# Reordering the queues of a quantised product and a factor layer: ctx scale, GpSimd pauses, rank sums

**Trace summary.** How to read it: one execution, slowest core, us unless ns; L and a number is a source line. 1 busy time by engine, 2 the same in 40 slices (tenths; PEclk the granted TensorE clock), 3 DMA queues, 4 the chain that set the end, 5 groups by cost and what they waited for, 6 DMA issues and landing times.

```text
span 222.6 us, 2191 instructions; the slowest of 8 cores (219.6 to 222.6 us)
## 1 busy us (share of the span) xinstructions
PE 119.1 (54%) x714; PEld 86.2 (39%) x714; DVE 177.0 (80%) x220; ACT 153.8 (69%) x229; POOL 89.5 (40%) x54
## 2 busy tenths in 40 slices
PE   5400033363330000000599569998869498799995
PEld 2000023252220000000484127754456387788884
DVE  0348798989999799977979999998999999861111
ACT  2499999899999944996099998889956092530000
POOL 1000079967800000999600009994679922000000
PEclk9999999999999999999999999999999799999999
DMA  4999999999999999999999975529960000121111
GB/s 132 236 312 331 347 352 339 339 359 333 344 349 347 340 356 343 347 300 303 347 324 340 342 271 188 190 106 289 284 266 27 25 4 19 50 70 46 53 47 50
DMA packets 9232, 52.59 MB, mean 236 GB/s; under 512 B 1026, under 2 KB 3074, under 8 KB 3076
## 3 DMA queue, kind: packets, MB, share of 16 engines
q1 hardware_dynamic: 9220, 52.44, 70.5%
HBM read 50.34 MB, written 2.10 MB: 236 GB/s over the span
## 4 chain that ended last, share of the span: by engine, by line
DVE 37%; PE 22%; DMA 21%; issue 8%; ACT 7%; SPq 3%; ACTq 1%; DVEq 0%
PE ps_f L821 17%; DMA stage<-x_rest 15%; DVE cmx L536 7%; DMA wq<-c_rest 6%; DVE sqm L541 6%; DVE wq L577 4%; DVE ctxo L572 4%; DVE f_lo L666 3%; DVE xo L641 3%; PE ps_t L719 2%; DVE f_lo L698 2%; PE ps_att L748 2%; ACT f_hi L422 2%; ACT ps_att L433 2%; DVE xnT L560 2%
## 5 line engine op out<-in xcount | busy, mean ns | idle before, releaser
L719 PE MATMUL ps_t<-ident,nbuf 128*128 128x128 f32 x128 | 24.9, 359 | 44.5 <-POOL nbuf L366 22.4
L821 PE MATMUL ps_f<-f_hi,xnT 128*128 128x256 f16 x256 | 43.5, 274 | 4.5 <-DVE f_lo L698 3.0
L719 PEld LDWEIGHTS ps_t<-ident,nbuf 128*128 128x128 f32 x128 | 20.4, 187 | 50.7 <-POOL nbuf L366 28.9
L821 PE MATMUL ps_f<-f_lo,xnT 128*128 128x256 f16 x128 | 35.2, 275 | 0.0
L541 DVE TENSOR_REDUCE sqm<-ps_att 128x1 f32<-128x1024 f32 x22 | 26.3, 1218 | 7.5 <-ACT ps_att L433 7.5
L748 PE MATMUL ps_att<-wq,xqT 128*128 128x512 bf16 x112 | 26.1, 380 | 5.1 <-DVE wq L577 5.1
L821 PEld LDWEIGHTS ps_f<-f_hi,xnT 128*128 128x128 f16 x256 | 25.3, 99 | 8.2 <-issue 5.2
L740 PE MATMUL ps_t<-ident,sc 128*128 128x128 f32 x4 | 1.5, 374 | 43.9 <-DVE sc L628 24.5
L388 POOL TENSOR_TENSOR xnT<-xnT,dscr 128x1024 f32<-128x1024 f32 x6 | 14.2, 2363 | 24.3 <-ACT dscr L446 24.3
L366 POOL TENSOR_SCALAR nbuf<-xo,ra,ta 128x1024 f32<-128x1024 f32 x8 | 9.5, 1194 | 31.0 <-DVE ta L618 27.6
L706 DVE SCALAR_TENSOR_TENSOR xo<-ps_f,sc,xo 128x256 f32<-128x256 f32 x16 | 7.7, 481 | 17.5 <-PE ps_f L821 17.5
(11 more groups left out here) (125 smaller groups left out, 324.9 us busy)
## 6 DMA issues: line engine op xcount, KB each, us to landing
stage<-x_rest SPq DMA_DIRECT2D x9, 1024.0 KB, 21.1
stage<-fac SPq DMA_DIRECT2D x8, 1024.0 KB, 17.5
stage<-c_rest SPq DMA_DIRECT2D x7, 1024.0 KB, 13.6
ctxo<-fac SPq DMA_DIRECT2D x6, 1024.0 KB, 7.9
wq<-c_rest SPq DMA_DIRECT2D x5, 1024.0 KB, 13.6
xo<-x_own SPq DMA_DIRECT2D x4, 1024.0 KB, 12.1
ctxo<-c_own SPq DMA_DIRECT2D x4, 1024.0 KB, 26.5
wq<-x_rest SPq DMA_DIRECT2D x3, 1024.0 KB, 33.3
```

Of the source, the lines that this page charges most:

```text
L719: last = pe.transpose(dst[:, k * P:(k + 1) * P], src[:, k * P:(k + 1) * P], ident[:, :])
L821: last = pe.matmul(dst, nT[:, t, s, k * P:(k + 1) * P], ff[:, cb, k, :], start=(k == 0 and i == 0), stop=(k == KT - 1 and i == len(parts) ...
```

**Starting point.**

- median of 3 runs: 227.43 us (226.28 to 231.7)
- the profiled execution, its own time: 224.4 us
- its span on the slowest core: 222.6 us (cores 219.6 to 222.6)
- VectorE busy: 177.0 us, 80%
- ScalarE busy: 153.8 us, 69%
- TensorE matmul busy: 119.1 us, 54%
- GpSimd busy: 89.5 us, 40%
- mean DMA: 236 GB/s over the span, 50.34 MB read
- chain that ended last, by engine: VectorE 37%, TensorE 22%, DMA 21%, issue 8%, ScalarE 7%

**Task.**

```python
def _fp8_quant_dequant(v):
    scale = 448.0 / jnp.maximum(jnp.max(jnp.abs(v)), 1e-12)      # one scale for the whole array
    return jnp.clip(v * scale, -448.0, 448.0).astype(jnp.float8_e4m3fn).astype(jnp.float32) / scale

# x, ctx: (4, 1024, 1024); mask: (4, 1, 1024); factors: (8, 1024, 1024); bias: (1024,)
att = jnp.einsum('bmk,bkn->bmn', _fp8_quant_dequant(_layernorm(x)), _fp8_quant_dequant(ctx)) + mask
x = x + att
mixed = jnp.einsum('btd,rde->bte', _layernorm(x), factors) / math.sqrt(8) + bias
return x + mixed
```

**Change tried.** Ctx scale: the last ctx unit is loaded as two halves and its maximum taken in two; the spread and scale come before tile x4 is rounded; the first ctx tile is scaled by VectorE into a free buffer while ScalarE makes its offset from the unscaled tile. GpSimd has waits (`way`) on VectorE's work: on the low part of the first factors (`way.1`) and on the last x tile (`way.9`). Unit 7 is summed wholly by GpSimd; units 14 and 15 wholly by VectorE; of units 8 to 13 GpSimd does the first halving, the second of 8 to 11 and the third of all. The second half's sums are written to one place (in `dscr`) and taken in two pieces where there were three. TensorE's sum of unit 2 goes ahead of ctx chunk 2, and that of unit 3 is cut in two around product 3. The last eight products change their order.

```diff
+Q_DIRECT = [('c', 0)]
-PIECES = [[(0, 4), (4, 4)], [(0, 2), (2, 4), (6, 2)]]
+PIECES = [[(0, 4), (4, 4)], [(0, 4), (4, 4)]]
 VECTOR_ORDER (from the last ctx unit; before, the part up to less.x4 was in code:)
-    ctx.15 ctop round.x4 cscale less.x4 alpha
-    round.c0 less.c0 round.c1 less.c1 ... round.c7 less.c7 ranks.4 add.0 add.1 add.2 inverse.0 ranks.5 inverse.1
-    ranks.6 low.0 inverse.2 ranks.7 low.1 add.3 ftop.0 add.4 inverse.3 low.2 inverse.4 fscale.0 add.5
-    flow.00 flow.01 round.x7 low.3 less.x7 inverse.5 add.6 result.00 twos.8 result.01 low.4 inverse.6
-    add.7 twos.9 low.5 twos.10 inverse.7 result.02 twos.11 twos.12 low.6 twos.13 twos.14 result.03
-    twos.15 low.7 ftop.1 result.04 fscale.1 result.05 flow.10 flow.11 result.06 flow.12 result.07
-    result.10 ... result.17
+    ctx.15 ctx.16 ctop.0 cscale.0 lift.c0 round.x4 alpha.0 less.x4
+    round.c0 round.c1 less.c0 ... less.c6 less.c7 add.0 add.1 add.2 inverse.0 ranks.4 inverse.1 add.3 low.0 ranks.5
+    inverse.2 low.1 ranks.6 inverse.3 low.2 ftop.0 add.4 fscale.0 add.5 flow.00 flow.01 round.x7 inverse.4 inverse.5
+    low.3 less.x7 twos.13 add.6 low.4 result.00 inverse.6 add.7 result.01 ranks.14 inverse.7 low.5 result.02 ranks.15
+    low.6 result.03 result.04 twos.12 low.7 ftop.1 fscale.1 result.05 flow.10 flow.11 result.07 result.06
+    result.15 result.13 result.11 result.10 result.16 result.14 result.17 result.12
 POOL_ORDER
-    (x0 to x3) round.x5 less.x5 fours.8 fours.9 round.x6 less.x6 fours.10 fours.11 fours.12 fours.13 fours.14
-    bias.0 bias.1 bias.2 fours.15 bias.3 bias.4 bias.5 bias.6 bias.7
+    (x0 to x3) round.x5 fours.7 less.x5 fours.8 fours.9 twos.7 round.x6 ones.7 less.x6 fours.10 fours.11 fours.12
+    way.1 fours.13 way.9 bias.0 twos.8 bias.1 twos.9 twos.10 bias.2 bias.3 ones.10 ones.9 twos.11 ones.11 ones.8
+    bias.4 ones.13 ones.12 bias.5 bias.6 bias.7 way.2 way.3
 TENSOR_ORDER
-    ranks.0 ranks.1 chunk.0 chunk.1 third.0 chunk.2 ... third.7 ranks.2 product.3 turn.0 ranks.3 turn.1 product.4
+    suma.0 sumb.0 suma.1 sumb.1 third.0 chunk.0 chunk.1 third.1 third.2 suma.2 sumb.2 chunk.2 ... third.7
+    suma.3 product.3 turn.0 sumb.3 turn.1 product.4
 ...
+                    if (w, u) == ('c', C_UNITS - 1):
+                        sp.dma_start(ring_slot(i)[:, 0:D], src[:, 0:D]).then_inc(st_in[ring_of(i)], 16)
+                        sp.dma_start(ring_slot(i)[:, D:2 * D], src[:, D:2 * D]).then_inc(c_last, 16)
 ...
+            def add_twos(f):                                   # GpSimd
+                po.wait_ge(f_pooled, FOURS.index(f) + 1)
+                s = f_slot(f)[0]
+                po.tensor_tensor(s[:, 0:2 * BW], s[:, 0:2 * BW], s[:, 2 * BW:4 * BW], ALU.add).then_inc(f_twos_pool, 1)
+            def add_ones(f):                                   # GpSimd; VectorE has the same pair
+                po.wait_ge(*twos_done(f))
+                s = f_slot(f)[0]
+                for free in unit_free(f):
+                    po.wait_ge(*free)
+                po.tensor_tensor(unit_sum(f), s[:, 0:BW], s[:, BW:2 * BW], ALU.add).then_inc(f_whole, 1)
+            def give_way(what):
+                if what < sum(NP):
+                    po.wait_ge(flo_done, what + 1)
+                else:
+                    po.wait_ge(*q_done(QSEQ.index(Q_DVE[-1])))
 ...
+            def lift(m):
+                y, _, _ = quantised(m)
+                dve.wait_ge(xnt_done, TB)
+                dve.tensor_scalar(y, c_tile(QSEQ[m][1])[0], col(SW), None, ALU.mult).then_inc(d_direct, 1)
```

More of the change, by code:

```diff
@@ L61 @@
 Q_FLOOR_ACT = [q for q in Q_POOL if q not in Q_FLOOR_POOL]
-PIECES = [[(0, 4), (4, 4)], [(0, 2), (2, 4), (6, 2)]]
+Q_DIRECT = [('c', 0)]
+Q_ACT = [q for q in QSEQ if q not in Q_DIRECT]
+PIECES = [[(0, 4), (4, 4)], [(0, 4), (4, 4)]]
 NP = [len(p) for p in PIECES]
 PE_F = PIECES[0][0][1]
[L73 to L76, removed]
 SCALAR_ORDER = """
[L78 to L83, removed]
+    sum.0 sum.1 dev.0 dev.1 sum.2 sum.3 dev.2 sum.4 dev.3 dev.4 sum.5 dev.5 sum.6 sum.7 dev.6 sum.8 dev.7 dev.8
+    sd.0 sum.9 dev.9 sum.10 dev.10 sum.11 dev.11 sum.12 sum.13 dev.12 dev.13 sum.14 dev.14 sum.15 sum.16 sum.17
+    dev.15 sum.18 sum.19 dev.16 dev.17 dev.18 dev.19 sum.20 sum.21 dev.20 sum.22 dev.21 sum.23 dev.22 sum.24
+    sum.25 dev.23 sum.26 dev.24 sum.27 dev.25 dev.26 dev.27 sum.28 sum.29 dev.28 dev.29 sum.30 sum.31 dev.30
+    dev.31 sroot.0 scale.x0 offset.x0 scale.x1 scale.x2 offset.x1 above.x1 floor.x1 offset.x2 scale.x3 offset.x3
+    above.x2 floor.x2 above.x3 floor.x3 scale.x4 offset.x4 offset.c0 scale.c1 scale.c2 offset.c1 offset.c2
+    scale.c3 scale.c4 scale.c5 offset.c3 offset.c4 scale.c6 offset.c5 offset.c6 scale.c7 scale.x5 offset.c7
+    scale.x6 offset.x5 offset.x6 above.x5 floor.x5 scale.x7 above.x6 square.0 square.1 norm.0 floor.x6 high.0
+    norm.1 square.2 high.1 bound.00 norm.2 square.3 high.2 bound.01 norm.3 offset.x7 fhigh.00 fhigh.01 square.4
+    square.5 high.3 norm.4 norm.5 high.4 square.6 norm.6 high.5 square.7 high.6 norm.7 bound.10 high.7 bound.11
+    fhigh.10 fhigh.11
@@ L91 @@
-    twos.15 low.7 ftop.1 result.04 fscale.1 result.05 flow.10 flow.11 result.06 flow.12 result.07
-    result.10 result.11 result.12 result.13 result.14 result.15 result.16 result.17
+    keep.0 peak.0 keep.1 peak.1 peak.2 peak.3 peak.4 ctx.0 peak.5 peak.6 root.0 peak.7 peak.8 take.0 peak.9
+    peak.10 take.1 peak.11 ctx.1 take.2 ctx.2 peak.12 peak.13 take.3 peak.14 take.4 peak.15 peak.16 ctx.3
+    peak.17 peak.18 peak.19 take.5 peak.20 take.6 peak.21 peak.22 ctx.4 take.7 peak.23 peak.24 peak.25 ctx.5
@@ new lines @@
+    peak.26 peak.27 peak.28 peak.29 ctx.6 peak.30 peak.31 xtop.0 xmax.0 xscale.0 ctx.7 ctx.8 ctx.9 ctx.10 ctx.11
+    ctx.12 ctx.13 ctx.14 ctx.15 ctx.16 ctop.0 cscale.0 lift.c0 round.x4 alpha.0 less.x4 round.c0 round.c1
+    less.c0 round.c2 less.c1 less.c2 round.c3 round.c4 less.c3 round.c5 less.c4 less.c5 round.c6 round.c7
+    less.c6 less.c7 add.0 add.1 add.2 inverse.0 ranks.4 inverse.1 add.3 low.0 ranks.5 inverse.2 low.1 ranks.6
+    inverse.3 low.2 ftop.0 add.4 fscale.0 add.5 flow.00 flow.01 round.x7 inverse.4 inverse.5 low.3 less.x7
@@ L93 @@
+    twos.13 add.6 low.4 result.00 inverse.6 add.7 result.01 ranks.14 inverse.7 low.5 result.02 ranks.15 low.6
+    result.03 result.04 twos.12 low.7 ftop.1 fscale.1 result.05 flow.10 flow.11 result.07 result.06 result.15
+    result.13 result.11 result.10 result.16 result.14 result.17 result.12
 """
 POOL_ORDER = """
-    round.x5 less.x5 fours.8 fours.9 round.x6 less.x6 fours.10 fours.11 fours.12 fours.13 fours.14
-    bias.0 bias.1 bias.2 fours.15 bias.3 bias.4 bias.5 bias.6 bias.7
+    xn.0 xn.1 xn.2 mask.0 xn.3 mask.1 xn.4 mask.2 xn.5 xn.6 mask.3 mask.4 xn.7 mask.5 mask.6 mask.7 floor.x0
@@ L97 @@
+    round.x0 less.x0 round.x1 less.x1 round.x2 round.x3 less.x2 less.x3 round.x5 fours.7 less.x5 fours.8 fours.9
+    twos.7 round.x6 ones.7 less.x6 fours.10 fours.11 fours.12 way.1 fours.13 way.9 bias.0 twos.8 bias.1 twos.9
+    twos.10 bias.2 bias.3 ones.10 ones.9 twos.11 ones.11 ones.8 bias.4 ones.13 ones.12 bias.5 bias.6 bias.7
+    way.2 way.3
 """
 TENSOR_ORDER = """
-    ranks.0 ranks.1 chunk.0 chunk.1 third.0 chunk.2 third.1 chunk.3 third.2 chunk.4 third.3 chunk.5
-    third.4 chunk.6 third.5 chunk.7 third.6 third.7 ranks.2 product.3 turn.0 ranks.3 turn.1 product.4
@@ L101 @@
-    turn.2 product.5 fmax.0 product.6 turn.3 second.00 turn.4 second.01 product.7 turn.5 second.02
-    second.03 turn.6 second.04 turn.7 second.05 fmax.1 second.06 second.07 second.10 second.11 second.12
-    second.13 second.14 second.15 second.16 second.17
+    maskrow.0 biasrow.0 xnt.0 xnt.1 xnt.2 xnt.3 xnt.4 xnt.5 xnt.6 xnt.7 xspread.0 cspread.0 suma.0 sumb.0 suma.1
+    sumb.1 third.0 chunk.0 chunk.1 third.1 third.2 suma.2 sumb.2 chunk.2 third.3 chunk.3 third.4 chunk.4 third.5
+    chunk.5 chunk.6 third.6 chunk.7 third.7 suma.3 product.3 turn.0 sumb.3 turn.1 product.4 turn.2 product.5
@@ L104 @@
+    fmax.0 product.6 turn.3 second.00 second.01 turn.4 product.7 turn.5 second.02 second.03 turn.6 second.04
+    turn.7 second.05 fmax.1 second.07 second.06 second.15 second.13 second.11 second.10 second.16 second.14
+    second.17 second.12
 """
@@ L110, with at @@
 FFN_SEQ = [tuple(int(d) for d in w.split('.')[1]) for w in TENSOR_ORDER.split() if w.startswith('second')]
+def at(order, kinds):
+    return [w for w in order.split() if w.split('.')[0] in kinds]
+SUMS_PE = [int(w.split('.')[1]) for w in at(TENSOR_ORDER, ('sumb',))]
+INNERMOST = [int(w.split('.')[1]) for w in at(VECTOR_ORDER, ('ranks',))]
+SUMS_DVE = [int(w.split('.')[1]) for w in at(VECTOR_ORDER, ('ranks', 'ones'))]
+SUMS_POOL = [int(w.split('.')[1]) for w in at(POOL_ORDER, ('ones',))]
+FOURS = [int(w.split('.')[1]) for w in at(POOL_ORDER, ('fours',))]
+TWOS_DVE = [int(w.split('.')[1]) for w in at(VECTOR_ORDER, ('twos',))]
+TWOS_POOL = [int(w.split('.')[1]) for w in at(POOL_ORDER, ('twos',))]
 def run_order(order, steps):
```

(104 more changed lines are left out.)

140 lines of the change are left out of this document (72 added, 68 removed).

**Estimate beforehand.** Loads bound the kernel up to the last ctx unit, VectorE to about 198 us, then TensorE for the last 21. Ctx scale 1.5 plus 7 of VectorE's freed 9 us makes 8.5 off 227.4: 219.0 us, range 213.5 to 225.5.

**Outcome.** New time over old: 0.9467, so faster.

The changed kernel takes 214.67 us (median of 4 runs, 214.01 to 215.76) against 228.94 us of the kernel before beside it (median of 4, 226.28 to 231.7): ratio 0.9467, 95% interval 0.9387 to 0.9548. The ratio leaves out the kernel before's two slow executions (over 230 us); against the other two, 226.9 us in the mean, the change takes 12.1 us off (10.3 to 13.9). The profiled execution took 214.91 us, with a span of 213.1 us on its slowest core (210.0 to 213.1).

What follows compares the result with a forecast made beforehand.

Steps and rivals of the forecast that it cites:

- the gain of the late stretches: From 133 us to the second half's start: 7 of the 9 us that VectorE frees were counted as gain.
- the ctx scale's share: Around the ctx maximum and first ctx tile: a shorter path to the scale, counted as 1.5 us saved.
- VectorE bounds the kernel from the last ctx unit to 198 us: From 133 to 198 us VectorE is the limit, busy 62.0 of 65 us; TensorE 56.2, GpSimd 40.8.
- the 9 us that VectorE frees: From 133 us on: VectorE's demand falls from 62.0 to about 53 us, through moved work (net 5) and shorter slow passes.
- two level engines wait for each other: Before the second half: VectorE needs about 53 us and TensorE about 52.6, so only 7 of 9 us arrive.
- The pauses and GpSimd's emptier middle save half of 7.7 us of slow VectorE passes: From 133 us on: six VectorE passes beside GpSimd take some 7.7 us too much; about half should be saved.
- The prediction's way to a slower kernel: GpSimd's added halvings (about 10 us) finish late, collide with VectorE's and delay the second half's maximum: about 230 us; slower 0.05.
- halving the last maximum: At the last ctx unit: taking its maximum in two halves takes about 1.1 of 2.28 us off the path.
- The scaling pass on VectorE: At the first ctx tile: the new scaling pass on VectorE costs up to 1.2 us.
- TensorE's 3.62 us sum moved into idle time brings product 3 nearly 2 us forward: TensorE's sum of unit 2, 3.62 us, goes into its idle time before 133 us; product 3 starts nearly 2 us sooner.

**Why the prediction was right, and in which term it was not.**

The forecast was 219.0 us (213.5 to 225.5), faster; measured were 214.67 us, and 12.1 us less than before where 8.5 were forecast. Direction and bottleneck were right; the gain of the late stretches was sized too small, single prices inside the sum were wrong, and the ctx scale's share came out right by luck.

The main cause of the outcome: the second-half factor sums left VectorE for GpSimd, and GpSimd's pauses made that harmless. Neither is worth more than a trace without the other. With the sums shared out as before but the pauses kept the kernel took 224.75 us (ratio to the kernel before 0.994); with the new sums but no pauses it took 227.47 us (1.0078); the pauses put alone into the kernel before gave 226.13 us (1.0017); both together 0.9467 (214.67 us).

- VectorE bounds the kernel from the last ctx unit to 198 us: right. With the sums shared out as before, its 16 halvings took 14.3 us instead of 1.4 (less two reduces of 2.28), and the stretch before the second half grew from 28.3 to 37.3 us.
- Of the 9 us that VectorE frees, 7 reach the start of the second half, because two level engines wait for each other: this is the mis-sized term, above all in the 9. In the two late stretches, from the last quantised ctx tile to the last low part of the factors, VectorE's busy time fell from 62.0 to 50.2 us, by 11.8, and their length from 64.5 to 54.6, by 9.9. The engines were not level: TensorE had 52.0 us to do there, and in a window of 28.8 us over the second of them it was busy 28.6 and VectorE 25.7. TensorE had become the limit of that stretch.
- The pauses and GpSimd's emptier middle save half of 7.7 us of slow VectorE passes: the step fails as it was put. The pauses saved nothing measurable of the old arrangement (226.13 us, ratio 1.0017, 0.9977 to 1.0058). The slow low part (3.17 us) that the price rested on was that of the slowest core; four of the eight cores had it at 1.28 to 1.30. Most of the 7.7 us (4.9 on that core) lay in VectorE's own halvings and went whole, because the halvings went: 16 of them took 13.0 to 13.7 us over the cores before, the two that stayed take 1.4. That is most of why VectorE freed more than the sum had.
- What the pauses did was not in the sum: they prevent a wait that the change itself would have made. Without them one pass of VectorE, the low part of four factor units, stood for 15.0 us instead of 1.3, until GpSimd's queue of added halvings and bias passes left its first gap of 0.08 us. It did so on 38 of 48 cores by their spans (223.6 to 225.9 us; the other ten 212.2 to 215.3), and one such core sets the time. The wait itself, and so the need for the pauses, is shown; why it comes and goes is not. With only the pause behind the last x tile left, GpSimd stopped sooner and the pass took 3.4 to 4.1 us (215.94 us in all). The prediction's way to a slower kernel named added GpSimd work that collides with VectorE, at 230 us; without the pauses that is what happened, at 227.5, on another pass than the one named.
- Ctx scale, 1.5 us, 1.1 of them from halving the last maximum: the total was met (24.9 to 23.3 us from the ctx maximum to the last ctx tile), but by luck. The halved unit's maximum was not earlier (107.0 to 107.4 us halved, and 109.2 in the profile of the changed kernel, against 106.9 to 107.4 whole). With tile x4 rounded behind the scale the first ctx tile was rounded only 0.6 us sooner behind the maximum. The other 1.0 us was not in the sum: in the ctx tiles' passes VectorE no longer takes the two passes of one tile in a row, so they start 1.14 us apart instead of 1.14 and 1.25 in turn, over eight tiles; this is read from the timelines and was not tried alone. The scaling pass on VectorE cost 0.75 us, not 1.2. The Trainium skill, "VectorE: DVE Perf Modes", section "The perf-mode tier table", has an fp32 tensor_scalar in SBUF in the 2x mode and a tensor_tensor in the 1x mode (1227 and 2293 ns for 2048 elements). The trace agrees in direction: 0.75 us beside 1.22 for a two-tensor pass of 1024, a factor of 1.6.
- TensorE's 3.62 us sum moved into idle time brings product 3 nearly 2 us forward: put back, it lengthened its stretch by 0.6 us and the kernel took 213.5 us (ratio 0.9431), not slower than with the change. TensorE was not the limit there.

Not settled: the pause behind the last x tile was not taken out with the other kept, and the new order of the last products and the two pieces instead of three were not tried alone. Why the low part is held for GpSimd's whole run when other two-input passes came in at the next GpSimd pass, why 10 of 48 cores escaped it, and the ctx maximum's own time (106.9 to 109.2 us between executions) are not explained.

**What to carry to other kernels.**

Before two-input passes are moved from VectorE to GpSimd, look for VectorE's passes with two SBUF inputs that fall into GpSimd's run, and count a run of GpSimd without a gap as the time that such a pass can stand, not as the time that it will. Two waits of GpSimd on VectorE left it idle for 1.2 and 2.0 us here and saved 13. Price such a collision on several cores and executions, since the slowest core's row may be an accident of load times, and one held core sets the time. Work that moves off the limiting engine pays until another one is full: 9.9 of 11.8 us here, until TensorE's queue filled its stretch. And where two passes of one tile follow each other on an engine, another tile's pass between them is worth a try: it gave 1.0 us over 16 passes.

**What the runs showed of the hardware.**

A VectorE pass with both tensor inputs in SBUF can be held while GpSimd's passes follow each other without a gap: 15.02 us instead of 1.27, ended 1.0 us behind a gap of 0.08 us, on all eight cores of one execution and, by their spans, 38 of 48 in six. It need not be: other passes with two SBUF inputs came in at the end of the GpSimd pass that ran, with no gap behind it, at all 106 such ends in the eight traces, and GpSimd's next pass was longer for it (1.70 us instead of 0.72). What tells the two apart is open. GpSimd is not slowed by a pass that waits (its four halvings took 9.31 us, 2.33 each), but it is when it starts into one that runs (3.27 and 3.28 us instead of 2.36). The same pass with one input in PSUM took 1.28 us beside GpSimd. The Trainium skill, "GPSIMD Engine Reference", section "Specifications", says that GpSimd shares its SBUF interfaces with VectorE and that two-input SBUF instructions contend; the trace agrees, and shows that this can be a wait of the whole run of passes.

TensorE's granted clock was 0.50, the 1.2 GHz level, in the last 10.4 us before its next matmul at 170.57 us, with nothing to do since 157.0; it was still 1.00 up to 158.5. The 48 matmuls behind them took 7.99 us instead of 5.40. The Trainium skill, "TensorE: Matmul & The Clock Gate", section "Part 1: The HAM clock gate (the "warmup" mystery)", has an idle array at half clock; this trace agrees with it from 160 us on.
